# Bilinear interaction on eight cores: tiles 2 and 3 of x read behind all chunks of w

### What is the reference?

```python
# r_feature_emb: (2048, 32, 64) float32;  bilinear_W: (496, 64, 64) float32
i_idx, j_idx = jnp.triu_indices(nf, k=1)
v_i = feature_emb[:, i_idx, :]
v_j = feature_emb[:, j_idx, :]
proj = jnp.einsum('bpd,pde->bpe', v_i, bilinear_W)
return proj * v_j
```

### Which lines change?

SyncE issues chunks 2 and 3 of w where it issued tile 2 of x, then waits for tile 0 of x as before, issues the other chunks of w, and then tiles 2 and 3 of x. Nothing else is changed.

```diff
             load_w(1)
             load_x(1)
             sp.wait_ge(w_loaded[0], 16)
+            load_w(2)
+            load_w(3)
+            sp.wait_ge(x_loaded[0], 16)
+            for c in range(4, CHUNKS):
+                load_w(c)
             load_x(2)
-            sp.wait_ge(x_loaded[0], 16)
             load_x(3)
-            for c in range(2, CHUNKS):
-                load_w(c)
 
             for s in range(STEPS):
```

### Where does the old version spend its time?

How to read it: one execution, slowest core, us unless ns; L and a number is a source line. 1 busy time by engine, 2 the same in 40 slices (tenths; PEclk the granted TensorE clock), 3 DMA queues, 4 the chain that set the end, 5 groups by cost and what they waited for, 6 DMA issues and landing times.

```text
span 123.0 us, 1285 instructions; the slowest of 8 cores (121.2 to 123.0 us)
## 1 busy us (share of the span) xinstructions
PE 78.5 (64%) x440; PEld 40.1 (33%) x440; DVE 78.3 (64%) x156; ACT 10.6 (9%) x17; POOL 0.7 (1%) x6
## 2 busy tenths in 40 slices
PE   0010299799898988989899999999997720000000
PEld 0000154345344543535545454465463400000000
DVE  0000029698989998899999999999999960000000
ACT  4000100201010110101101011011010000000000
POOL 2000000000000000000000000000000000000000
PEclk9999999999999999999999999999999998555555
DMA  4999999999699799999994999999989999999994
GB/s 128 234 299 301 328 313 341 316 343 440 274 374 364 261 374 379 359 354 348 338 351 147 413 421 356 348 354 336 369 356 364 348 333 351 366 354 343 361 348 170
DMA packets 6342, 40.77 MB, mean 331 GB/s; under 512 B 704, under 2 KB 704, under 8 KB 6336
## 3 DMA queue, kind: packets, MB, share of 16 engines
q1 hardware_dynamic: 6336, 40.70, 93.0%
HBM read 8.19 MB, written 32.51 MB: 331 GB/s over the span
## 4 chain that ended last, share of the span: by engine, by line
DVE 32%; PE 28%; DMA 10%; issue 9%; SPq 1%; ACT 1%; DVEq 0%
DVE stage L254 25%; PE slot L205 23%; DMA x_sb<-x 10%; DVE stage L245 7%; PE turn_bank L189 5%; ACT xT L171 1%; SPq L127 1%; SPq L123 0%; DVEq L237 0%
## 5 line engine op out<-in xcount | busy, mean ns | idle before, releaser
L205 PE MATMUL slot<-w_raw,xT 64*128 64x448 f32 (+12 forms) x376 | 69.3, 484 | 7.3 <-DVE stage L254 4.2
L254 DVE TENSOR_TENSOR stage<-slot,x_sb 128x448 f32<-128x448 f32 (+12 forms) x124 | 52.9, 486 | 19.5 <-PE slot L205 18.8
L205 PEld LDWEIGHTS slot<-w_raw,xT 64*128 64x128 f32 x376 | 33.2, 188 | 36.9 <-issue 15.4
L245 DVE TENSOR_TENSOR stage<-slot,x_sb 128x960 f32<-128x960 f32 (+7 forms) x32 | 29.4, 920 | 2.6 <-PE slot L205 2.3
L189 PE MATMUL turn_bank<-ident,x_sb 128*128 128x128 f32 x64 | 11.2, 296 | 13.3 <-DMA x_sb<-x 13.3
L171 ACT COPY xT<-turn_bank 128x512 f32<-128x512 f32 x16 | 9.4, 585 | 79.6 <-PE turn_bank L189 79.6
L189 PEld LDWEIGHTS turn_bank<-ident,x_sb 128*128 128x128 f32 x64 | 6.9, 144 | 21.2 <-issue 16.2
L171 ACT ACT_TABLE_LOAD x1 | 1.3, 1283 | 0.7 <-PEq L302 0.7
L157 POOL TENSOR_SCALAR_AFFINE_SELECT ident<-ident 128x128 f32<-128x128 f32 x1 | 0.3, 292 | 0.2 <-POOL ident L155 0.2
L155 POOL MEMSET ident<- 128x128 f32 x1 | 0.2, 204 | 0.3 <-POOLq L302 0.3
L302 POOL MEMSET const-bfloat16-1.0<- 128x1 bf16 x1 | 0.1, 101 | 0.0
## 6 DMA issues: line engine op xcount, KB each, us to landing
out<-stage SPq DMA_DIRECT2D x32, 992.0 KB, 5.7
x_sb<-x SPq DMA_DIRECT2D x4, 1008.0 KB, 11.7
w_raw<-w SPq DMA_DIRECT2D x8, 496.0 KB, 14.3
```

What stands on the lines that cost most here:

```text
L205: nc.tensor.matmul(slot[number % SLOTS][:, half * BANK:half * BANK + (q - p) * E], stacked[half * D:(half + 1) * D, g, s % 2, :], w_raw[ha ...
L245: done = nc.vector.tensor_tensor(bass.AP(out_a.tensor, out_a.offset, [out_a.ap[0], ((b - a) * E, 2), (E, n), (1, E)]), slot[number % SLOTS ...
L254: done = nc.vector.tensor_tensor(stage[:, s % STAGES, a * E:(a + q - p) * E].rearrange("b (p e) -> b p e", e=E), slot[number % SLOTS][:, h ...
```

### How fast was the old version?

| what | value |
|---|---|
| time, median of 3 runs | 124.19 us (123.76 to 124.25) |
| profiled execution, its own time | 124.33 us |
| its span on the slowest core | 123.0 us (cores: 121.2 to 123.0) |
| mean granted TensorE clock of that core | 0.921 |
| PE busy | 78.5 us (64%) |
| DVE busy | 78.3 us (64%) |
| ACT busy | 10.6 us (9%) |
| main DMA queue | 40.70 MB, its packets 93.0% of 16 engines' span |
| HBM read, written | 8.19 MB, 32.51 MB: 331 GB/s over the span |
| one store (992 KB), issue to landing | median 5.7 us, 32 of them |
| one load of x (1008 KB), issue to landing | median 11.7 us, 4 of them |
| one load of w (496 KB), issue to landing | median 14.3 us, 8 of them |

### Did it help?

Change in run time: +3.3%.

| | time, median | ratio to before |
|---|---|---|
| before | 124.22 us (123.76 to 124.45, 6 runs) | |
| tiles 2 and 3 of x behind all chunks of w | 128.19 us (127.71 to 128.75, 6 runs) | 1.0334 (95% interval 1.0308 to 1.0360) |

The kernel is 3.3% slower: 4.0 us, where 2.2 us were forecast. The profiled execution took 128.75 us; its slowest core is again core 2, with a span of 127.4 us (123.0 before).

The account below looks back on a forecast made before the run. Stores were taken to bound the kernel. Store 2's delay of 3.4 us at worst, or 1.3 us with tile 3 early, partly filled by compute running ahead, was taken together as +2.2 us, to 126.4 us, range 124.1 to 128.4 us.

Parts of the forecast that it names:

- Stores bound the kernel, a gap is mostly kept: Store queue to the end: stores leave every 2.85 us, VectorE needs 2.45 us a step, so gaps mostly stay.
- its two delays of store 2: At store 2: 3.4 us later in the worst case, 1.3 us if tile 3 lands at 28.5 us.
- a part that compute was to win back: First few stores after the gap: compute runs ahead by up to 0.4 us a step, filling part of it.
- Tile 3 takes the place of the last chunk and lands at 30.6 us: End of the loads: tile 3 of x takes the last w chunk's place, issued 12.4 us, landed 30.6 us.
- The wait of store 2 for store 0's landing: Before the change: store 2 waited for store 0 alone, issued at 20.2 us and landed at 33.4 us.
- the later tile of the pair sets everything: At step 2: tiles 2 and 3 share their turn, so the step must wait for tile 3.
- From landing to store 6.2 us: Step 2, sized from the start (13.97 to 20.15 us): store 2 leaves 6.2 us after tile 3 lands, at 36.8 us.
- The dips between early stores vanish and the time stays: First stores: they leave staggered, tile 3 lands by 28 us, time stays 124.2 us; chance within 0.5% was 0.22.

### Why was the prediction right in direction and too small in size?

- Main cause. The kernel got 4.0 us slower (124.22 to 128.19 us) because store 2 leaves about 4 us later, which stops the queue of stores, and that queue is the limit from there to the end. Store 2 is the first store that needs the moved tile 3 of x. Over the eight cores it left at a median 37.0 us in place of 32.9 us, and the last store 3.5 us later. With nothing but store 2 held back, in the old order of loads and with compute untouched, a delay of store 2 by a median 6.0 us moved the last store by 5.1 us and the time, which is that of the slowest core, by 6.35 us.
- "Stores bound the kernel, a gap is mostly kept": right, and more so than was said. The forecast of 2.2 us lies between its two delays of store 2, 1.3 us (tile 3 early) and 3.4 us (tile 3 late), less a part that compute was to win back, because VectorE works 2.45 us a step and the stores leave every 2.85 us. That last step failed: between store 2 and the last store the delay shrank only from 4.1 to 3.5 us. In the run with store 2 held back compute was many steps ahead and it shrank only from 6.0 to 5.1 us. Finished steps in stock brought back little: behind the pause the DMA engines moved 348 to 360 GB/s, as in the kernel before (347 to 352).
- "Tile 3 takes the place of the last chunk and lands at 30.6 us": right, 30.4 us on the slowest core; the median core had it at 29.1 us. The wait of store 2 for store 0's landing, at 33.4 us in the kernel before, was also read rightly, and so was that the later tile of the pair sets everything: with only tile 3 late the kernel took 128.33 us, with both 128.19.
- "From landing to store 6.2 us": too small, it was 7.9 us. This is the term that made the forecast too small: with 6.2 us the median core's store 2 would have left at 29.1 + 6.2 = 35.3 us, 2.4 us later than before, where 4.1 us were measured. The row it came from was step 0 of the kernel before. From the transposes to VectorE's first work on the step both steps took 3.6 us (13.97 to 17.59 us there, 30.46 to 34.07 us here), as TensorE's products were as slow in step 0 (1004 to 1217 ns) as in step 2. The difference is in the second of the three units. In step 0 no further pair is transposed, and the last two large products took 717 and 767 ns. In step 2 of the changed kernel the four transposes of the next pair come in between and took 1.11 us in place of 0.66, the granted clock was still 0.50 until 36.8 us, the last two large products took 1004 ns each, and VectorE waited 1.65 us for the second unit. With 60 extra transposes that kept TensorE busy through most of the wait the clock stayed at 1.00, the 7.9 us became 5.3 us, and the kernel took 1.9% more than before (1.2 to 2.6%) in place of 3.3%.
- So of the median core's 4.1 us at store 2, some 1.5 us are the late landing (29.1 + 5.3 = 34.4 against 32.9 us), and 2.6 us (7.9 - 5.3) are the half clock that the wait for it brought on. In time the clock's part measured 1.8 us, with 0.8 to 2.7 us possible by the intervals. The Trainium skill, "TensorE: Matmul & The Clock Gate", section "HAM oscillation — how this bites in real kernels", tells of this mechanism: TensorE waits for a DMA, is throttled, and starts the next piece of work at the low clock. The trace agrees, with a granted clock of 0.50 (1.2 GHz of 2.4) from 26.6 us, after TensorE had stood still since 22.6 us.
- "The dips between early stores vanish and the time stays": did not come about. Tile 3 landed at 28.8 us at the earliest, not by 28, and on the slowest core the pause of 5.3 us outweighed the one dip of 1 us by far.
- What stays open: with both tiles ahead of the last four chunks store 2 left as early as before, and yet the ratio was 1.0029 (1.0007 to 1.0050). What sets the stores' rate of some 350 GB/s a core (the DMA engines, the memory, or that only two stores are in flight) no run here separates.

### What carries over to other kernels?

Where the stores limit a kernel to its end, find the first store that the change delays and what it waited for before: only the part of the delay beyond that wait counts, and most of that part stays (3.5 of 4.1 us and 5.1 of 6.0 us here, by the median core). Here two half-megabyte chunks ahead of the tiles cost 0.3%, four cost 1.1% and six 3.3%. Size the work after a new wait of TensorE by rows at the low clock and from the same kind of step, not by the nearest row that begins with the same wait.

### What did the runs show of the hardware that was not expected?

- The clock came back late: on core 2 of the changed kernel the granted clock was 0.50 until 36.8 us though the transposes had begun at 30.46 us. Transposes alone kept the clock up: 42 extra ones in the wait held 1.00 on seven cores of eight, 60 on all eight.
- One core can set the time: in the profiled execution with 42 extra transposes the core whose clock fell sent store 2 at 36.3 us, the median core at 34.6 us, and had the longest span, 125.5 us.
- The granted clock that the profile shows doesn't tell all of the start: in the changed kernel it reads 1.00 at 16.6 us, but the first four products there took 1001 to 1216 ns, as the first four of step 2 did at 0.50 (1004 to 1217 ns), where step 2 of the kernel before, at 1.00, had 562 to 693 ns.
